# Place of the vector engine's remainders of keys and values in an eight-core state-space, attention and gated-block kernel

## Chip, cores and metric

The kernel runs on all 8 cores of one Trainium2 chip, each with 4 of the 32 images. The metric is device microseconds of the slowest core; lower is better.

## What is computed

The reference, cut to what matters here:

```python
h = _L0_tok_ref(log_dt, inv_A_real, A_imag, B_ri, x, 256)          # 32 images, 256 tokens of 256
h = concatenate([cls_tok, h], axis=1)                              # one class row ahead of each image
h = h + attn(_layernorm(h), ln_w, ln_b, Wq, Wkv, q_gamma, k_gamma, Wo)
h = h + ffn(_layernorm(h), Win, bin_, W1, b1, W2, b2, Wout, bout)

def attn(x, ...):                    # 16 heads of 64
    xn = ln_w * (x - mean) / sqrt(var + 1e-05) + ln_b
    q, k, v = xn @ Wq, *split(xn @ Wkv)
    q, k = rmsnorm(q, q_gamma, 8.0), rmsnorm(k, k_gamma, 8.0)      # per head
    return softmax(q @ k.T) @ v, joined over heads, @ Wo

def ffn(x, ...):                     # 64 gates, each a sum over 16 inner units
    s = x @ Win + bin_
    g = sum over i of relu(s * W1[i] + b1[i]) * W2[i], + b2
    return g @ Wout + bout
```

## The kernel before

A preamble (the first 65 us or so) makes the tokens. Then `image_program` works through the four images of the core, numbered 0 to 3. All engines follow one order, made by `schedule()` (line 979) and stored in `ORDER`: for each image 16 slots, one per head. In a slot an engine does its part of `attention`, then `back` (the output projection and the gated block of the image before), then `front` (projections of the next image, and the last ones of this image), then `gates` and `pre` (normalisation of a later image). The engines run their own queues in order and meet only at semaphores.

**Attention.** In slot s TensorE makes the scores of heads s and s+1 (even slots, line 1432), multiplies the turned probabilities of head s-4 with the values (line 1461) and turns the exponentials of head s-3 (line 1446). VectorE takes the maxima of head s (`max_and_bias`, two instructions of line 1783), ScalarE the exponentials of head s-1 (line 1650) and the high 16-bit part of the turned probabilities of head s-3 (line 1666). VectorE then writes the remainder of those probabilities (`copy_probs`, line 1798), which TensorE needs for its product in the next slot.

**Two parts.** Matrices are held as two 16-bit parts. TensorE leaves a result in a PSUM bank; ScalarE copies it out as the high part; VectorE subtracts that part from the bank and writes the rest, the *remainder* (line 1900 for values, 1908 for keys, two instructions, 1904 for queries).

**Front jobs.** `NEXT_FRONT` (line 917) lists the jobs of images 1 to 3, each with a slot, counted so that slot s of an image's front stands in slot s+8 of the image before or slot s-8 of the image itself. A name says what a job makes: `qt0` to `qt3` queries, `k00` to `k11` keys before their scaling, `v00` to `v11` values, `kt0` to `kt3` the keys turned, `rs0` and `rs1` the sums of squared queries (16 small matmuls, line 1524), `u` two columns for the class row, `xt` the turned tokens; `lc`, `pc` and `xb` belong to the class row of the image before. So in the slots 12 to 15 of an image stand, on TensorE: v00 and rs0; v01 and pc; kt0 and k10; xb and k11; and in the slots 0 to 6 of the next: v10 and kt1; qt2; qt3; v11 and rs1; lc and xt; k00 and kt2; k01 and kt3.

**Two banks for all of them.** The jobs take the banks 5 and 6 in turn, in the order in which they stand. Before a job TensorE waits until the job two before it has been copied out of the bank for good:

```python
front = Jobs(FRONT_ORDER, lambda i, b, name: psum[5 + i % 2], s["front_ready"], ...)
def wait_bank(self, eng, b, name):
    if self.before[b.add, name] is not None:
        image, job = self.before[b.add, name]
        self.wait_copied(eng, At(image), job)
```

For v, q and kt jobs that is VectorE's remainder, for k jobs ScalarE's copy, for the others VectorE's copy. A job that counts as copied has to come in VectorE's queue in the order of the list. So xb waits for kt0's remainder, k10 for that of v01 (in the order after the change; before, for the copy of pc), and qt2 for that of v10.

**Gates.** The gated block takes 16 steps. Step i is a relu on ScalarE (line 1745) and a multiplication on VectorE (gate(0) line 2013, gate(1) line 2015, the others line 2017), which waits for that relu. `GATE_SLOTS` puts step 0 in slot 13 of the following image, steps 1 and 2 in slots 14 and 15, 3 in slot 0 of the image after that, 4 in slot 1, 5 and 6 in slot 2, 7 in slot 3, 8 in slot 4, 9 in slot 5, 10 and 11 in slot 6. Both engines do them at the end of a slot, behind that slot's front jobs. Image 0's gates thus begin in image 1's slot 13: the change from image 0 to 1 has none, those from 1 to 2 and from 2 to 3 have them.

**VectorE's queue** in a slot, before the change: the maxima (`max_and_bias`), an output group in every fourth slot (line 1816), `copy_probs`, small steps, then the front jobs with the remainders (`front_job` called from `front_work`), the gates, and statistics of a later image (`pre_work`). At slots 0 and 8 the maxima are preceded by four small steps of lines 1831 to 1839.

Of the kernel before, what the change touches and what calls it, by code (L numbers as in the profile page):

```python
# [232 lines left out]
def preamble_program(nc, psum, wt, ins, tokens, cls):  # L233
# [5 lines left out]
    with ctx:  # L239
# [591 lines left out]
        def _(pool):  # L831
# [58 lines left out]
            for k in range(BLOCKS):  # L890
# [26 lines left out]
NEXT_FRONT = [("lc", -4, "act"), ("xt", -4, "dve"), ("k00", -3, "act"), ("k01", -2, "act"), ("qt0", 2, "dve"),  # L917
# [4 lines left out]
CLASS_JOBS = ("lc", "pc", "xb")  # L922
# [55 lines left out]
def schedule():  # L978
# [6 lines left out]
    for b in range(BATCHES):  # L985
        for slot in range(HEADS):
            order.append(("attention", b, slot))
            if b == 0 and slot in CLASS_SLOTS:
                order.append(("class", 0, CLASS_SLOTS[slot]))
            if b == BATCHES - 1:  # L990
                order.append(("rows", b, slot - ROWS_FROM))
            if b >= 2:
                order.append(("back", b - 2, HEADS + slot))
            if b >= 1:
                order.append(("back", b - 1, slot))
            order.append(("back", b, slot - HEADS))
            if b == 0 and slot in FIRST_SLOTS:
                order += [("front", f, n) for f, n in FIRST_SLOTS[slot]]
            else:
                fronts = [("front", b, slot + FRONT_SHIFT), ("front", b + 1, slot - FRONT_SHIFT)]  # L1000

                order += fronts if slot == FRONT_SHIFT - 4 else reversed(fronts)
            if b >= 2:
                order.append(("gates", b - 2, HEADS + slot))
            if b >= 1:
                order.append(("gates", b - 1, slot))
                if b + 1 < BATCHES:
                    order.append(("pre", b + 1, slot - FRONT_SHIFT))
            if b == 0 and 1 <= slot <= len(PRE_SLOTS):
                order.append(("pre", 1, PRE_SLOTS[slot - 1]))  # L1010
            if b + 2 < BATCHES:
                order.append(("pre", b + 2, slot - FRONT_SHIFT - HEADS))
# [190 lines left out]
def image_program(nc, psum, wt, tokens, cls, out):  # L1203
# [3 lines left out]
    with ctx:  # L1207
# [96 lines left out]
        def images(eng, attention, front_work, back_work, pre_work=nothing, gates=nothing, rows=nothing,  # L1304
                   directions=nothing):

            work = {"attention": attention, "front": front_work, "back": back_work, "pre": pre_work, "gates": gates,
                    "rows": lambda b, slot: rows(eng, slot), "class": lambda b, part: directions(eng, part)}
# [449 lines left out]
        def _(dve):  # L1758
# [60 lines left out]

            def attention(b, slot):  # L1820
                last = b.add == BATCHES
                started = b.add > 0
                if slot % 8 == 0 and not last:

# [14 lines left out]
                    at.did(ts(r, n, -1.0, None, ALU.mult))  # L1839
                if not last:  # L1840
                    max_and_bias(b, slot)
                if slot == AV_LAG - 1 and started:
# [91 lines left out]
            def front_work(b, slot):  # L1934
# [32 lines left out]
                for n in in_slot(FRONTS[b.add], slot, "dve"):  # L1967
                    front_job(b, n)

# [54 lines left out]

            images(dve, attention, front_work, back_work, pre_work, gates, class_rows.vector, cls.vector)

# [68 lines left out]
```

## Time and profile before

| what | value |
|---|---|
| time, median of 3 runs | 364.68 us (364.18 to 377.85) |
| the profiled execution's own time | 365.44 us |
| its span on the slowest core (core 3) | 363.7 us |
| spans of the 8 cores | 359.6 to 363.7 us |
| TensorE, VectorE, ScalarE, GpSimd busy | 82%, 80%, 66%, 35% of the span |

The span runs from the first to the last instruction of core 3; the time includes 1.7 us around it. Times in the views are microseconds from the span's start. A timeline row gives start, length, engine, line, operation, output <- inputs and shapes, and in square brackets the idle time of the engine ahead of it with what ended it. The output or input `bank` is a PSUM bank, its number left out. `i_g<-turning` is a gate, `turning<-i_inner` a relu, `i_v<-bank` on ScalarE a high part of values, on VectorE its remainder.

### The profile page before, as it was taken

The page shows a single profiled execution, that of the slowest core. Times are in us where ns is not written, and L with a number is a line of the kernel's source. Part 1 is how long each engine was busy: PE and PEld are TensorE (multiplying, and loading weights), DVE is VectorE, ACT ScalarE, POOL GpSimd, SP SyncE. Part 2 cuts the span into 40 slices and gives each one's busy share as a digit, 9 for nine tenths or more (in the row PEclk, how much of TensorE's full clock was granted, in tenths as well). Part 3 has the DMA queues.
Part 4 walks back from the last instruction along what each step waited for, and adds up shares of the span by engine and source line. Part 5 has one row for each costly group of instructions (what it writes and reads, how often), then busy time and mean ns, then how long its engine had stood idle before and what let it go on. Part 6 is the DMA issues. An engine that isn't in the chain of part 4 may idle for free.

```text
span 363.7 us, 8662 instructions; the slowest of 8 cores (359.6 to 363.7 us)
## 1 busy us (share of the span) xinstructions
PE 298.5 (82%) x3179; PEld 221.5 (61%) x3179; DVE 290.0 (80%) x869; ACT 238.4 (66%) x618; POOL 129.0 (35%) x114
## 2 busy tenths in 40 slices
PE   2696265999785789988999978889999989989865
PEld 1696253474564477665678656667776767766622
DVE  6799997653877887997877699798869998867676
ACT  4797363041976777867666888784779896567324
POOL 6599980053085043361223235212332320100020
PEclk9999999896999999999999999999999999999998
DMA  7993022640000000000000000000000000000000
GB/s 181 286 307 129 0 72 76 57 33 3 0 2 2 1 3 2 0 2 4 0 2 2 0 3 3 2 0 3 31 1 3 2 0 2 32 2 2 0 29 30
DMA packets 9105, 11.86 MB, mean 33 GB/s; under 512 B 4820, under 2 KB 7128, under 8 KB 8936
## 3 DMA queue, kind: packets, MB, share of 16 engines
q1 hardware_dynamic: 8920, 11.28, 12.3%
q8 instruction: 25, 0.41, 0.4%
q14 instruction: 16, 0.13, 0.1%
q10 hardware_dynamic: 144, 0.03, 0.0%
HBM read 9.21 MB, written 2.10 MB: 31 GB/s over the span
## 4 chain that ended last, share of the span: by engine, by line
PE 45%; DVE 21%; ACT 8%; issue 5%; POOL 3%; DVEq 0%; ACTq 0%; POOLq 0%
PE bank L1501 8%; PE bank L1573 5%; PE bank L1446 4%; PE bank L1461 4%; DVE i_scaled L1783 4%; DVE i_pt L1798 4%; PE bank L1432 4%; PE bank L1524 3%; PE bank L1515 3%; DVE i_g L2017 2%; DVE i_ss L1941 2%; PE bank L180 1%; ACT i_pt L1666 1%; ACT turning L1745 1%; ACT i_e L1650 1%
## 5 line engine op out<-in xcount | busy, mean ns | idle before, releaser
L1650 ACT ACTIVATE i_e<-bank,i_nb,i_rq 128x256 f32<-128x256 f32 x128 | 71.3, 570 | 3.4 <-DVE i_scaled L1783 3.2
L1783 DVE TENSOR_SCALAR_CACHE_REDUCE i_scaled<-bank,i_nrq,i_nru 128x256 f32<-128x256 f32 x128 | 64.2, 538 | 0.5 <-PE bank L1432 0.5
L1666 ACT ACTIVATE i_pt<-bank 128x512 f16<-128x512 f32 x64 | 38.7, 605 | 25.7 <-PE bank L1446 25.7
L1798 DVE TENSOR_TENSOR i_pt<-bank,i_pt 128x512 f16<-128x512 f32 x64 | 43.9, 686 | 11.8 <-ACT i_pt L1666 11.8
L1378 POOL TENSOR_TENSOR i_rk<-i_ss,k_half 128x16 f32<-128x16 f32 x8 | 23.2, 2904 | 79.7 <-DVE i_ss L1946 79.7
L1501 PE MATMUL bank<-k_w,i_xnt 128*128 128x512 f16 x192 | 47.7, 387 | 4.6 <-DVE i_xnt L1878 4.3
L1461 PE MATMUL bank<-i_v,i_pt 128*128 128x64 f16 x768 | 33.4, 194 | 17.1 <-DVE i_pt L1798 17.0
L1461 PEld LDWEIGHTS bank<-i_v,i_pt 128*128 128x128 f16 x768 | 27.0, 98 | 31.5 <-DVE i_pt L1798 26.0
L1446 PE MATMUL bank<-k_consts,i_e 128*128 128x128 f32 x256 | 40.6, 281 | 0.0
L1378 POOL TENSOR_TENSOR i_rq<-i_ss,k_half 128x16 f32<-128x16 f32 x8 | 23.3, 2918 | 28.8 <-DVE i_ss L1890 28.8
L1501 PEld LDWEIGHTS bank<-k_w,i_xnt 128*128 128x128 f16 x192 | 18.4, 101 | 23.4 <-ACT i_ce L1714 5.0
L1345 POOL TENSOR_TENSOR i_rstd<-i_mv,k_half 128x2 f32<-128x2 f32 x8 | 5.6, 697 | 74.9 <-DVE i_mv L1985 39.9
L1573 PE MATMUL bank<-k_wo,d_w_t 128*128 128x256 f32 x128 | 31.0, 384 | 0.0
L1432 PE MATMUL bank<-i_kt,i_qt 64*128 64x256 f16 x384 | 27.1, 275 | 1.8 <-ACT i_e L1650 1.8
L1446 PEld LDWEIGHTS bank<-k_consts,i_e 128*128 128x128 f32 x256 | 27.1, 142 | 0.2
L1650 ACT ACTIVATION_READ_ACCUMULATOR i_e<-bank,i_nb,i_rq 128x1 f32 x128 | 26.9, 210 | 0.0
L1709 ACT ACTIVATE i_sq<-bank 128x512 f32<-128x512 f32 x16 | 9.6, 598 | 24.1 <-PE bank L1501 24.1
L496 PE MATMUL bank<-t_xnc,k_w 128*128 128x1 f32 x96 | 20.6, 352 | 5.7 <-DMA k_w<-wq 5.7
L1573 PEld LDWEIGHTS bank<-k_wo,d_w_t 128*128 128x128 f32 x128 | 23.0, 190 | 3.8 <-issue 1.3
L1515 PE MATMUL bank<-i_xnt,k_w 128*128 128x256 f16 x192 | 23.3, 273 | 2.2 <-DVE i_v L1900 1.4
L496 PEld LDWEIGHTS bank<-t_xnc,k_w 128*128 128x128 f32 x96 | 20.6, 332 | 6.0 <-issue 6.0
L1432 PEld LDWEIGHTS bank<-i_kt,i_qt 64*128 64x128 f16 x384 | 16.4, 95 | 10.4 <-issue 5.8
(278 smaller groups left out, 649.9 us busy)
## 6 DMA issues: line engine op xcount, KB each, us to landing
k_w<-wkv SPq DMA_DIRECT2D x2, 1024.0 KB, 15.0
d_w_t<-wqk_t SPq DMA_DIRECT2D x1, 2048.0 KB, 22.7
k_w<-wq SPq DMA_DIRECT2D x1, 1024.0 KB, 9.4
k_wo<-wo SPq DMA_DIRECT2D x1, 1024.0 KB, 25.0
tokens<-turning SPq DMA_DIRECT2D x4, 256.0 KB, 2.1
out<-x_all SPq DMA_DIRECT2D x4, 256.0 KB, 2.2
x_all<-tokens SPq DMA_DIRECT2D x16, 48.0 KB
t_ct<-x SPq DMA_DIRECT2D x1, 512.0 KB, 6.5
```

The lines of the kernel that those rows point to most:

```text
L496: last = mm(class_cols[:, j:j + 1], wt.w[:, c, j * P:(j + 1) * P], xnc[:, c:c + 1], start=(c == 0), stop=(c == LC - 1))
L1378: pool.tensor_tensor(dst[:, :, heads_of], ss[:, which, :, heads_of], wt.half[:, 0:TT * 8].rearrange("p (t h) -> p t h", t=TT), ALU.pow).th ...
L1432: ins = mm(score_bank(b, h + half)[:, t * SEQ:(t + 1) * SEQ], qt[par][rows, i, pair, t * P:(t + 1) * P], kt[par][rows, j, pair, :], start= ...
L1446: last = tr(bank[:, lo:lo + P], e[h % EXP_BUFS][:, t, k * P:(k + 1) * P], ident[:, :])
L1461: last = mm(psum[4][:, lo:lo + DH], pt[h % 2][:, i, k, t * P:(t + 1) * P], v[b.parity][:, j, k, h * DH:(h + 1) * DH], start=(n == 0), stop ...
L1501: last = mm(bank[:, :], xnt16[:, i, c, t * P:(t + 1) * P], wt.w16[j][:, c, col:col + 512], start=(n == 0), stop=(n == 5))
L1515: last = mm(bank[:, pr * SEQ:(pr + 1) * SEQ], wt.w16[j][:, c, col:col + P], xnt16[:, i, c, :], start=(n == 0), stop=(n == 5))
L1573: mm(dst, ot[:, c, t * P:(t + 1) * P], wt.wo[:, c, :], start=(c == 0), stop=False)
L1650: run(e[h % EXP_BUFS][:, t, :], score_bank(b, h)[:, t * SEQ:(t + 1) * SEQ], ACT.Exp, scale=rq[b.parity][:, t, h:h + 1], bias=nb[:, t, h:h ...
L1666: run(pt[h % 2][:, 0, :, :].rearrange("p k q -> p (k q)"), psum[TURN_BANK][:, :], ACT.Copy).then_inc(s["phi_ready"], 1)
L1783: ts(scaled[t][:, :], score_bank(b, h)[:, t * SEQ:(t + 1) * SEQ], nrq[:, t, h:h + 1], nru[:, t, h:h + 1], ALU.mult, ALU.min, accum_out=nb[ ...
L1798: tt(lo, psum[TURN_BANK][:, :], hi, ALU.subtract).then_inc(s["pt_copied"], 1)
```

## The change

VectorE's part of `attention` is cut in two: `maxima` comes first, then `splits`, then the rest of `attention`. `splits` does the remainders of v and kt jobs of images 1 to 3 that the order before had at the end of the slot before. `front_work` leaves them out. In `NEXT_FRONT` rs0 now stands ahead of v00, pc ahead of v01 and rs1 ahead of v11, since copies must come in the list's order; that moves TensorE's matmuls of these jobs too. Remainders of queries stay where they were, and so does all of image 0's front. No instruction is added or removed.

```diff
-              ("qt1", 3, "dve"), ("u", 3, "dve"), ("v00", 4, "dve"), ("rs0", 4, "dve"), ("v01", 5, "dve"),
+              ("qt1", 3, "dve"), ("u", 3, "dve"), ("rs0", 4, "dve"), ("v00", 4, "dve"), ("pc", 5, "dve"),
...
+REMAINDERS_BEHIND = ("v0", "v1", "kt")
...
         for slot in range(HEADS):
+            order.append(("maxima", b, slot))
+            if slot or b:
+                order += [("splits", b, slot - 1 + FRONT_SHIFT), ("splits", b + 1, slot - 1 - FRONT_SHIFT)]
             order.append(("attention", b, slot))
...
-            def attention(b, slot):
-                last = b.add == BATCHES
-                started = b.add > 0
-                if slot % 8 == 0 and not last:
+            def maxima(b, slot):
+                if slot % 8 == 0:
...
-                if not last:
-                    max_and_bias(b, slot)
+                max_and_bias(b, slot)
+
+            def attention(b, slot):
+                last = b.add == BATCHES
+                started = b.add > 0
...
                 for n in in_slot(FRONTS[b.add], slot, "dve"):
-                    front_job(b, n)
+                    if not b.add or n[:2] not in REMAINDERS_BEHIND:
+                        front_job(b, n)
+
+            def splits(b, slot):
+                if 0 < b.add < BATCHES:
+                    for n in in_slot(FRONTS[b.add], slot, "dve"):
+                        if n[:2] in REMAINDERS_BEHIND:
+                            front_job(b, n)
...
+            images(dve, attention, front_work, back_work, pre_work, gates, class_rows.vector, cls.vector,
+                   maxima=maxima, splits=splits)
```

VectorE's queue of image 1 from the middle of slot 14 to the middle of slot 15, before:

```order
L1809 RECIPROCAL i_rinv<-i_den 128x2x4
L1908 SCALAR_TENSOR_TENSOR i_kt<-bank,k_gam,i_kt 128x256 x2
L2015 TENSOR_SCALAR i_g<-turning,k_cols 128x128
L1769 BN_STATS i_bn<-x_all 128x6 x2
L1771 MEMSET i_carrier 128x1
L1773 BN_AGGR i_mv<-i_bn 128x2 x2
L1926 TENSOR_SCALAR i_mv<-i_mv 128x2
L1783 TENSOR_SCALAR i_scaled,i_nb<-bank,i_nrq,i_nru 128x256 x2
L1816 TENSOR_TENSOR d_w_t<-bank,i_rinv 128x2x256
L1798 TENSOR_TENSOR i_pt<-bank,i_pt 128x512
```

and now (lines are some 4 to 12 higher in the changed file):

```order
L1813 RECIPROCAL i_rinv<-i_den 128x2x4
L2027 TENSOR_SCALAR i_g<-turning,k_cols 128x128
L1773 BN_STATS i_bn<-x_all 128x6 x2
L1775 MEMSET i_carrier 128x1
L1777 BN_AGGR i_mv<-i_bn 128x2 x2
L1931 TENSOR_SCALAR i_mv<-i_mv 128x2
L1787 TENSOR_SCALAR i_scaled,i_nb<-bank,i_nrq,i_nru 128x256 x2
L1913 SCALAR_TENSOR_TENSOR i_kt<-bank,k_gam,i_kt 128x256 x2
L1820 TENSOR_TENSOR d_w_t<-bank,i_rinv 128x2x256
L1802 TENSOR_TENSOR i_pt<-bank,i_pt 128x512
```

The remainder of kt0 (`i_kt<-bank`) has moved behind gate(1) (`i_g<-turning`), the statistics and the maxima of slot 15, ahead of the output group and the probabilities' remainder.

VectorE's queue at the change from slot 0 to slot 1 of image 2, before:

```order
L1946 TENSOR_SCALAR i_ss<-i_ss,k_rms_scale 128x2x8
L1900 TENSOR_TENSOR i_v<-bank,i_v 128x512
L1908 SCALAR_TENSOR_TENSOR i_kt<-bank,k_gam,i_kt 128x256 x2
L2017 SCALAR_TENSOR_TENSOR i_g<-turning,k_cols,i_g 128x128
L1783 TENSOR_SCALAR i_scaled,i_nb<-bank,i_nrq,i_nru 128x256 x2
L1798 TENSOR_TENSOR i_pt<-bank,i_pt 128x512
L1804 TENSOR_TENSOR i_den<-i_esum,i_ecls 128x8
L1904 TENSOR_TENSOR i_qt<-bank,i_qt 128x512
```

and now:

```order
L1951 TENSOR_SCALAR i_ss<-i_ss,k_rms_scale 128x2x8
L2029 SCALAR_TENSOR_TENSOR i_g<-turning,k_cols,i_g 128x128
L1787 TENSOR_SCALAR i_scaled,i_nb<-bank,i_nrq,i_nru 128x256 x2
L1905 TENSOR_TENSOR i_v<-bank,i_v 128x512
L1913 SCALAR_TENSOR_TENSOR i_kt<-bank,k_gam,i_kt 128x256 x2
L1802 TENSOR_TENSOR i_pt<-bank,i_pt 128x512
L1808 TENSOR_TENSOR i_den<-i_esum,i_ecls 128x8
L1909 TENSOR_TENSOR i_qt<-bank,i_qt 128x512
```

The remainders of v10 and kt1 stood ahead of gate(3); now they stand behind it and behind the maxima of slot 1.

TensorE's queue in slot 12 of image 1, from the gated block's input matmuls to the product of slot 13, before:

```order
L1624 MATMUL bank<-turning,k_w_in 64x128 x4
L1501 MATMUL bank<-k_w_0,i_xnt 128x512
L1501 MATMUL bank<-k_w_1,i_xnt 128x512
L1501 MATMUL bank<-k_w_0,i_xnt 128x512 x2
L1501 MATMUL bank<-k_w_1,i_xnt 128x512
L1501 MATMUL bank<-k_w_0,i_xnt 128x512
L1524 MATMUL bank<-k_consts,i_qsq 128x2 x8
L1461 MATMUL bank<-i_v,i_pt 128x64 x12
```

and now:

```order
L1628 MATMUL bank<-turning,k_w_in 64x128 x4
L1528 MATMUL bank<-k_consts,i_qsq 128x2 x8
L1505 MATMUL bank<-k_w_0,i_xnt 128x512
L1505 MATMUL bank<-k_w_1,i_xnt 128x512
L1505 MATMUL bank<-k_w_0,i_xnt 128x512 x2
L1505 MATMUL bank<-k_w_1,i_xnt 128x512
L1505 MATMUL bank<-k_w_0,i_xnt 128x512
L1465 MATMUL bank<-i_v,i_pt 128x64 x12
```

The job rs0 (`i_qsq`) has moved ahead of the job v00 (the five rows above it before).

## Rows read from the trace of the kernel before

**Rows 1.** Busy time per engine in one window; then clock, DMA share, GB/s:
```profile
core 3: us, PE busy (x) PEld busy (x) DVE busy (x) ACT busy (x) POOL busy (x), PEclk, DMA share, GB/s
193.00:257.00 64.00, 56.77 (x584) 42.53 (x584) 55.03 (x178) 48.94 (x136) 19.29 (x13) 1.00 0.02 6
```
**Rows 2.** Waits between 129 and 320 us: total us, times, longest:
```profile
PE bank L1461 <- DVE i_pt L1798: 11.3, 18, 1.7
...
DVE i_kt L1908 <- ACT i_kt L1700: 6.4, 8, 1.6
DVE i_v L1900 <- ACT i_v L1685: 6.2, 6, 1.4
```
**Rows 3.** Timeline of TensorE, change from image 1 to 2: rs0, v01, pc, k10, xb, product, qt2:
```profile
196.78 1.84 PE L1524 MATMUL bank<-k_consts,i_qsq 128*128 128x2 f32 x16
...
199.74 1.46 PE L1501 MATMUL bank<-k_w,i_xnt 128*128 128x512 f16 x6
201.12 0.61 PE L1544 MATMUL bank<-k_consts,i_cp 16*128 16x16 f32 x4
...
204.13 1.46 PE L1501 MATMUL bank<-k_w,i_xnt 128*128 128x512 f16 x6
...
206.31 1.07 PE L1552 MATMUL bank<-i_cpt,i_xn 128*128 128x16 f32 x8
...
210.76 0.52 PE L1461 MATMUL bank<-i_v,i_pt 128*128 128x64 f16 x12 [1.32 <-DVE i_pt L1798]
...
215.56 1.49 PE L1515 MATMUL bank<-i_xnt,k_w 128*128 128x256 f16 x12 [0.46 <-DVE i_v L1900]
```
**Rows 4.** Timeline of ScalarE, the same stretch: v01, relu(2), probabilities, v10, relu(3), relu(7):
```profile
201.23 0.60 ACT L1685 ACTIVATE i_v<-bank 128x512 f16<-128x512 f32 x1 [0.65 <-PE bank L1501]
...
209.68 0.49 ACT L1745 ACTIVATE turning<-i_inner,k_cols 128x128 f32<-128x128 f32 x1
...
211.79 0.60 ACT L1666 ACTIVATE i_pt<-bank 128x512 f16<-128x512 f32 x1 [0.43 <-PE bank L1446]
...
213.52 0.60 ACT L1685 ACTIVATE i_v<-bank 128x512 f16<-128x512 f32 x1 [0.65 <-PE bank L1501]
...
214.73 0.50 ACT L1745 ACTIVATE turning<-i_inner,k_cols 128x128 f32<-128x128 f32 x1
...
225.00 0.48 ACT L1745 ACTIVATE turning<-i_inner,k_cols 128x128 f32<-128x128 f32 x1
```
**Rows 5.** Timeline of VectorE, the same stretch, slot 12 of image 1 to slot 5:
```profile
197.68 0.69 DVE L1900 TENSOR_TENSOR i_v<-bank,i_v 128x512 f16<-128x512 f32 x1 [1.37 <-ACT i_v L1685]
...
205.38 0.88 DVE L1908 SCALAR_TENSOR_TENSOR i_kt<-bank,k_gam,i_kt 128x256 f16<-128x256 f32 x2 [0.48 <-ACT i_kt L1700]
207.13 0.28 DVE L2015 TENSOR_SCALAR i_g<-turning,k_cols 128x128 f32<-128x128 f32 x1 [0.87 <-ACT turning L1745]
...
208.49 0.54 DVE L1783 TENSOR_SCALAR_CACHE_REDUCE i_scaled<-bank,i_nrq,i_nru 128x256 f32<-128x256 f32 x1
...
209.42 0.69 DVE L1816 TENSOR_TENSOR d_w_t<-bank,i_rinv 128x512 f32<-128x512 f32 x1
...
211.39 0.34 DVE L2017 SCALAR_TENSOR_TENSOR i_g<-turning,k_cols,i_g 128x128 f32<-128x128 f32 x1
...
214.82 0.68 DVE L1900 TENSOR_TENSOR i_v<-bank,i_v 128x512 f16<-128x512 f32 x1
...
216.20 0.34 DVE L2017 SCALAR_TENSOR_TENSOR i_g<-turning,k_cols,i_g 128x128 f32<-128x128 f32 x1
...
226.77 0.34 DVE L2017 SCALAR_TENSOR_TENSOR i_g<-turning,k_cols,i_g 128x128 f32<-128x128 f32 x1
...
235.21 0.88 DVE L1908 SCALAR_TENSOR_TENSOR i_kt<-bank,k_gam,i_kt 128x256 f16<-128x256 f32 x2 [1.36 <-ACT i_kt L1700]
```
**Rows 6.** Timeline of VectorE, change from image 0 to 1: kt0 and kt2:
```profile
142.89 0.88 DVE L1908 SCALAR_TENSOR_TENSOR i_kt<-bank,k_gam,i_kt 128x256 f16<-128x256 f32 x2 [0.48 <-ACT i_kt L1700]
...
171.04 0.88 DVE L1908 SCALAR_TENSOR_TENSOR i_kt<-bank,k_gam,i_kt 128x256 f16<-128x256 f32 x2 [1.63 <-ACT i_kt L1700]
```
**Rows 7.** Busy time per engine late in the program, columns as in rows 1:
```profile
350.00:355.00 5.00, 2.62 (x15) 1.09 (x16) 3.80 (x14) 2.32 (x7) 1.27 (x1) 0.85 0.15 52
```

More of the change, by code:

```diff
@@ L1304, in images @@
         def images(eng, attention, front_work, back_work, pre_work=nothing, gates=nothing, rows=nothing,
-                   directions=nothing):
-            work = {"attention": attention, "front": front_work, "back": back_work, "pre": pre_work, "gates": gates,
+                   directions=nothing, maxima=nothing, splits=nothing):
+            work = {"maxima": maxima, "splits": splits, "attention": attention, "front": front_work, "back": back_work, "pre": pre_work, "gates": gates,
                     "rows": lambda b, slot: rows(eng, slot), "class": lambda b, part: directions(eng, part)}
@@ L2023, in gates @@
                         tt(g[0][:, :], g[0][:, :], g[1][:, :], ALU.add).then_inc(s["gates_ready"], 1)
-            images(dve, attention, front_work, back_work, pre_work, gates, class_rows.vector, cls.vector)
+            images(dve, attention, front_work, back_work, pre_work, gates, class_rows.vector, cls.vector,
+                   maxima=maxima, splits=splits)
 def tower(nc, ins, out):
```

6 rows, old and new, of the table NEXT_FRONT are left out of this document.

## The prediction

> **What bounds the kernel now.** I read the busy time of a steady image first, then the table of waits over the three images' worth of slots in which the moved instructions lie, then the timelines of TensorE, ScalarE and VectorE through one change of image. In the 64 us of [rows 1] TensorE is busy for 56.8 and VectorE for 55.0: neither is full, so the time is set by how the engines wait for each other. [Rows 2] shows the waits that the change is about: between 129 and 320 us VectorE stands idle 6.4 us ahead of the remainders of keys and 6.2 us ahead of those of values (8 and 6 waits), each time for ScalarE's high part. TensorE in turn waits 11.3 us for the remainders of the probabilities. By this table alone, 24 remainders in a later place should win time. The timelines say what else hangs on them: a remainder is the last read of bank 5 or 6, and the job after next may not start until it is done. In [rows 3] the job xb starts at 206.31; the remainder of kt0, which frees its bank, runs in [rows 5] from 205.38 for 0.88, that is until 206.26. The bank is handed over within 0.05 us. The same holds for qt2 at 215.56, which already waits 0.46 us for the remainder of v10 (214.82 + 0.68 = 215.50).
>
> **The change part by part.** No instruction is added or taken away; all costs are waits. Each remainder of v and kt of images 1, 2 and 3 (8 each, 24 in all) goes behind the two maxima of the next slot. A pair of maxima takes 0.93 us of VectorE (208.49 to 209.42 in [rows 5]), but what counts is everything ahead of it in VectorE's queue: the rest of the old slot, and there gate(i), which waits for relu(i), the last work of ScalarE in that slot.
>
> I follow the change from image 1 to 2 in this trace's times, keeping every duration.
> - Slot 12: rs0 now stands before v00. It takes 1.84 us in its row, about 1.7 until the next matmul ([rows 3], 196.78). So v00's high part and its remainder come 1.7 later: 197.68 becomes 199.4, done 200.1. Before v01 now stands pc as well, which took 0.55 (its row, 201.12, is 0.61 long), from 199.74 to 200.3. So v01 starts at 200.3 instead of 199.74.
> - Slots 13 and 14: v01's high part followed 1.49 after its start and took 0.60 (201.23 in [rows 4]); a relu behind it takes 0.49 (its row at 209.68), less 0.1 of overlap. Now this gives gate(0) at 202.8, the maxima behind it 0.27 later at 203.1, v01's remainder 0.93 later at 204.0, and 0.74 later the bank of k10: 204.74 against 204.13, 0.6 late.
> - Slot 15: gate(1), 207.13, waits for relu(1) behind k10, so it is 0.6 late too, and so are the maxima: 208.49 becomes 209.1. Behind them kt0's remainder starts at 210.03 (before: 205.38), ends 0.88 later, and xb starts at 210.96 against 206.31. TensorE stands still for more than 4 us, with k11 and the scores of the next image queued behind xb. Of this it had 1.32 to give, its wait ahead of 210.76.
> - Slot 0: behind xb come k11, its two copies and relu(2) on ScalarE: 209.68 less 206.31 is 3.37, and 0.53 later gate(2) can run. So gate(2) is at 214.86 against 211.39: 3.47 late, with the maxima behind it.
> - Slot 1: from relu(2) at 209.68 to relu(3) at 214.73 ScalarE took 5.05, of which 0.43 and 0.65 were idle ([rows 4]). Without these, and less some 0.2, since queued instructions overlap by about 0.1 where an idle stood, 3.75 are left: gate(3) comes at 218.6 against 216.20, 2.4 late. The maxima follow, then v10's remainder 0.93 later, then 0.74 later qt2: 220.53 against 215.56, **5.0 late**. VectorE waits for qt2 itself (its remainder was not moved), so the loop is 5.0 late from here.
> - Slot 3: rs1 now stands before v11, so relu(7) comes another 1.7 later. It ended at 225.48 and gate(7) ran at 226.77 ([rows 4, 5]): about 1.25 of room. Cost 0.45 (between 0 and 1.7; I take the rows' own gap).
> - Slots 5 to 7: the waits ahead of kt2 (1.36 at 235.21) and kt3 go, but gate(9), right behind, needs relu(9) of the same ScalarE queue, which comes straight after kt2's high part. So only about 0.5 is won, and 0.79 (the pair, start to start) goes ahead of the probabilities' remainder instead. I take +0.4 for both (between -2.7, if the 1.36 and at most as much at kt3 were won whole, and +0.8).
>
> That is 5.0 + 0.45 + 0.4 = **5.8 us for image 2**. The change to image 3 repeats the chain with the same jobs, gates and relus, so I take 5.8 again. The change to image 1 has no gates on its way. Its kt0 remainder ran at 142.89 after a wait of 0.48 [rows 6]. Without the wait it could start at 142.4; now the statistics of a later image (about 1.2, from gate(1) at 207.13 to 208.49 less the gate) and the maxima (0.93) go ahead: 144.5, so xb is 1.6 late. Some 0.4 of that TensorE has to give, which leaves the probabilities 1.2 late; the maxima ahead of v10's remainder add 0.93, so 2.1. Then the wait of 1.63 ahead of kt2 (171.04) is really won, less the 0.79 that moves behind: **+1.3** (between -1.6, if nothing but that wait counted, and +2.1).
>
> The sum is 1.3 + 5.8 + 5.8 = 12.9 us on the profiled execution's own 365.44, hence 378.3. The median of the runs shown, 364.68, is 0.76 lower, so I forecast 377.6. Between the images the slots 7 to 11 hold no moved instruction; TensorE and VectorE take turns there (11.3 us of waits for the probabilities in [rows 2]), so I expect no give-back there.
>
> The bounds: for images 2 and 3 at least the 3.47 of gate(2) less those 2.7, 0.75 each; at most 5.8 plus the whole 1.7 of rs1, 7.5 each. With image 1 that is -0.1 to 17.1, so 364.6 to 381.8 on the median.
>
> A rule weighed. [Rows 5] show VectorE's idle ahead of kt0 (0.48) and kt2 (1.36). The Trainium skill's Perfetto Trace Analysis, Identifying the Most-Contended Engine, says to take the engine with the highest occupancy and improve that one first; VectorE's gaps would be the target, and by it the change gains (the first rival). Against it stands the same page's Matmuls section: independent matmul groups should rotate through banks so that the copying-out of one overlaps the matmuls of the next. With two banks that rotation is what the handover at 206.26 and 206.31 shows, and holding a bank over a whole slot breaks it; by this rule the result is slower. The first would give rival 1's 352 to 358, the second a time like my sum's; the trace bears out the second at that one handover.
>
> **The rivals.**
> 1. *The idle is won* (faster). VectorE does the remainders where it used to wait, xb and qt2 find enough other work ahead of them on TensorE. For it: the 12.6 us of waits in [rows 2]. Against it: the handovers with 0.05 us of room. All of it would give 364.7 - 12.6 = 352.1, half of it 358.4. It decides as long as xb starts less than 1.2 us later than before: relu(2) ended at 210.17 and gate(2) ran at 211.39, so that much passes unnoticed. Chance 0.05.
> 2. *Gain and loss cancel.* The stall at xb is real but is made up by the waits that go (4.2 us an image on average, 12.6 over three) and by TensorE's own waits for the probabilities. Then 12.9 less most of 12.6, some 365 to 370, in the middle 367. For it: image 1 comes out nearly so in my sum. Against it: gate(1) to gate(4) run only when ScalarE has done the job that TensorE could not start. Chance 0.12.
> 3. *The clock falls in the new gaps.* Late in the program TensorE works 2.62 of 5 us and the granted clock's mean is 0.85 there [rows 7]. If each of the four long gaps (at xb and qt2, images 2 and 3) cost 2 us more through matmuls at 1.2 GHz, about 385. Against it: the wait of 1.32 leaves the clock at 1.00 in [rows 1]; no row has a gap of 4 us amid full work. Chance 0.08.
> 4. That the change does not do what it says: the order shows all 24 moved, so I give it nothing.
>
> **How the numbers follow.** My forecast 377.6 has 0.75; the rivals 0.05, 0.12 and 0.08. The range takes in a good part of the bounds' lower half and most of rival 3: 369.5 to 383. A measurement of this kernel can tell a change from none at about 2%, here 7.3 us: faster needs less than 357.4, slower more than 372.0. Slower has my 0.75, of which I leave 0.03 to sums that end below 372, and rival 3: 0.80. Same has rival 2, those 0.03 and the weaker half of rival 1: 0.17. Faster 0.03.
>
> **What would show it.** In the profile of the changed kernel TensorE should wait some 4 us for VectorE's kt0 remainder ahead of xb (line 1556 there), on the way to images 2 and 3, and 2 to 3 us ahead of qt2 for that of v10. VectorE's waits ahead of v and kt remainders should be nearly gone, and in their place its gates should wait 1 to 2 us each for ScalarE's relu, most of all gate(1), gate(2) and, through rs1, gate(7). An image should last some 6 us longer from image 1's slot 12 on; image 1 itself about 1 us. I am wrong if xb starts right behind the transposes of slot 15 as before, if the gates don't wait, or if the slots 7 to 11 get shorter by what the others lose.

## The result and the profile after

The changed kernel took 386.06 us (median of 4 runs, 385.34 to 396.95), against 364.18 to 377.85 for the kernel before, run four times in the same comparison: slower, with a ratio of 1.0587 [1.0541, 1.0633]. The forecast was 377.6, its range ended at 383.0. The profiled execution took 386.57 us, its span on the slowest core (core 4) is 384.8, 21.1 more than before's 363.7.

On the chips of the experiments most cores of every kernel, that of before included, showed a mean granted clock near 0.89, so beside each ratio stands **d**, the median span of the cores whose clock was 0.94 or more, less that of before's cores of this kind on the same chip (360.9 to 361.5 us there). By this measure the changed kernel, run again on one of these chips, has d = +20.0 us.

Waits of the changed kernel between 129 and 320 us: total us, times, longest, as in [rows 2]:

```profile
DVE i_g L2029 <- ACT turning L1749: 12.7, 9, 3.9
...
PE bank L1556 <- DVE i_kt L1913: 8.0, 3, 3.9
...
PE bank L1465 <- DVE i_pt L1802: 6.4, 7, 1.3
PE bank L1519 <- DVE i_v L1905: 6.2, 3, 2.5
...
DVE i_g L2027 <- ACT turning L1749: 4.7, 2, 2.4
...
DVE i_v L1905 <- ACT i_v L1689: 2.6, 3, 0.9
```

VectorE's waits ahead of the remainders are nearly gone: that for keys has no row any more, that for values fell from 6.2 to 2.6. In their place VectorE waits 4.7 us at gate(1) (line 2027) and 12.7 at the gates from gate(2) on (line 2029), and TensorE 8.0 us ahead of xb (line 1556) and 6.2 ahead of qt2 (line 1519), three times each, once per change of image. The wait for the probabilities' remainder shrank from 11.3 to 6.4, so not all of the new waits add to the time.

TensorE at the change from image 1 to 2 (start, length, engine, line, operation; idle ahead in square brackets), to be laid beside [rows 3]:

```profile
206.40 1.47 PE L1505 MATMUL bank<-k_w,i_xnt 128*128 128x512 f16 x6 [0.42 <-DVE i_v L1905]
...
212.63 1.06 PE L1556 MATMUL bank<-i_cpt,i_xn 128*128 128x16 f32 x8 [3.94 <-DVE i_kt L1913]
213.54 2.42 PE L1505 MATMUL bank<-k_w,i_xnt 128*128 128x512 f16 x6
215.89 1.46 PE L1436 MATMUL bank<-i_kt,i_qt 64*128 64x256 f16 x12
...
223.73 2.42 PE L1519 MATMUL bank<-i_xnt,k_w 128*128 128x256 f16 x12 [2.46 <-DVE i_v L1905]
226.08 1.46 PE L1436 MATMUL bank<-i_kt,i_qt 64*128 64x256 f16 x12
```

The two stalls stand where the prediction put them. But look at the lengths behind them. Six matmuls of 512 columns took 1.46 in [rows 3]; k11, the same six, takes 2.42 here, and so does qt2 (1.49 in [rows 3]). The twelve of the scores take 1.46 us; further down rows of undisturbed scores read 0.83. The clock says the same (busy time per engine, then clock, DMA share, GB/s; columns as in [rows 1], which had 1.00 throughout; a clock of 1.00 is 2.4 GHz, 0.50 is 1.2):

```profile
158.00:166.00 8.00, 8.00 (x54) 5.41 (x53) 4.21 (x15) 2.63 (x10) 3.22 (x2) 0.58 0.00 0
162.00:166.00 4.00, 4.00 (x33) 2.53 (x31) 1.62 (x5) 1.80 (x7) 1.58 (x1) 0.50 0.00 0
196.00:210.00 14.00, 12.27 (x122) 8.69 (x120) 7.69 (x27) 9.65 (x28) 2.91 (x1) 1.00 0.00 1
210.00:220.00 10.00, 7.37 (x54) 4.35 (x55) 6.86 (x27) 4.58 (x13) 0.70 (x1) 0.83 0.01 2
220.00:228.00 8.00, 5.54 (x59) 3.78 (x57) 5.05 (x15) 5.11 (x14) 4.94 (x3) 0.79 0.00 0
```

VectorE in the same stretch (gate(1), maxima, kt0, gate(2), gate(3), v10), to be laid beside [rows 5]:

```profile
209.40 0.29 DVE L2027 TENSOR_SCALAR i_g<-turning,k_cols 128x128 f32<-128x128 f32 x1 [2.35 <-ACT turning L1749]
210.76 0.54 DVE L1787 TENSOR_SCALAR_CACHE_REDUCE i_scaled<-bank,i_nrq,i_nru 128x256 f32<-128x256 f32 x1
...
211.70 0.87 DVE L1913 SCALAR_TENSOR_TENSOR i_kt<-bank,k_gam,i_kt 128x256 f16<-128x256 f32 x2
...
217.50 0.35 DVE L2029 SCALAR_TENSOR_TENSOR i_g<-turning,k_cols,i_g 128x128 f32<-128x128 f32 x1 [2.96 <-ACT turning L1749]
...
221.79 0.35 DVE L2029 SCALAR_TENSOR_TENSOR i_g<-turning,k_cols,i_g 128x128 f32<-128x128 f32 x1 [0.76 <-ACT turning L1749]
...
222.99 0.69 DVE L1905 TENSOR_TENSOR i_v<-bank,i_v 128x512 f16<-128x512 f32 x1
```

The remainder of kt0 follows gate(1) and the maxima without a wait of its own; its wait has become gate(1)'s 2.35 us, and the one at gate(2), 2.96, is the stall at xb come back by way of ScalarE.

Image 1 has a low stretch too, though no wait above 1.29 stands ahead of it on that change of image (TensorE, slot 3 of image 1: product, rs1, v11, scores):

```profile
157.20 0.52 PE L1465 MATMUL bank<-i_v,i_pt 128*128 128x64 f16 x12 [1.17 <-DVE i_pt L1802]
...
158.03 2.28 PE L1528 MATMUL bank<-k_consts,i_qsq 128*128 128x2 f32 x16
160.17 2.72 PE L1505 MATMUL bank<-k_w,i_xnt 128*128 128x512 f16 x6
162.83 1.46 PE L1436 MATMUL bank<-i_kt,i_qt 64*128 64x256 f16 x12
```

Here a wait of 1.17 is followed by rs1, sixteen matmuls of two columns each, and it is behind these that v11 takes 2.72. In the old list v11 stood first.

### The profile page after: what moved, and what is told of

Its sections match the earlier page's. It is cut to its first block, busy times and chain, and to the rows that moved or that the text cites. A ratio compares the mean times of both kernels' runs of the same rounds, so it can differ in the third digit from the quotient of the medians.

```text
span 384.8 us, 8662 instructions; the slowest of 8 cores (378.1 to 384.8 us)
## 1 busy us (share of the span) xinstructions
PE 313.0 (81%) x3179; PEld 228.1 (59%) x3179; DVE 290.4 (75%) x869; ACT 238.0 (62%) x618; POOL 128.8 (33%) x114
## 4 chain that ended last, share of the span: by engine, by line
PE 48%; DVE 20%; ACT 10%; issue 7%; POOL 3%; DMA 1%; ACTq 0%; DVEq 0%; POOLq 0%; SPq 0%
PE bank L1505 11%; PE bank L1577 6%; PE bank L1450 4%; PE bank L1465 4%; PE bank L1436 4%; DVE i_scaled L1787 4%; PE bank L1528 4%; PE bank L1519 4%; DVE i_pt L1802 3%; ACT i_e L1654 2%; ACT turning L1749 2%; DVE i_g L2029 2%; PE bank L1579 1%; DVE i_kt L1913 1%; PE bank L1556 1%
## 5 line engine op out<-in xcount | busy, mean ns | idle before, releaser
L1505 PE MATMUL bank<-k_w,i_xnt 128*128 128x512 f16 x192 | 52.2, 415 | 5.6 <-DVE i_xnt L1883 4.3
L1465 PEld LDWEIGHTS bank<-i_v,i_pt 128*128 128x128 f16 x768 | 28.3, 100 | 27.8 <-DVE i_pt L1802 19.0
L1465 PE MATMUL bank<-i_v,i_pt 128*128 128x64 f16 x768 | 34.6, 197 | 12.4 <-DVE i_pt L1802 12.1
L1577 PE MATMUL bank<-k_wo,d_w_t 128*128 128x256 f32 x128 | 32.4, 397 | 0.0
L1436 PE MATMUL bank<-i_kt,i_qt 64*128 64x256 f16 x384 | 30.5, 299 | 1.8 <-ACT i_e L1654 1.8
L1519 PE MATMUL bank<-i_xnt,k_w 128*128 128x256 f16 x192 | 24.8, 283 | 7.0 <-DVE i_v L1905 6.2
L2029 DVE SCALAR_TENSOR_TENSOR i_g<-turning,k_cols,i_g 128x128 f32<-128x128 f32 x56 | 18.2, 346 | 13.1 <-ACT turning L1749 12.8
L1436 PEld LDWEIGHTS bank<-i_kt,i_qt 64*128 64x128 f16 x384 | 17.8, 102 | 16.0 <-issue 10.2
L1689 ACT ACTIVATE i_v<-bank 128x512 f16<-128x512 f32 x16 | 9.6, 598 | 26.4 <-PE bank L1505 26.4
```

The lines of the kernel that those rows point to most:

```text
L1436: ins = mm(score_bank(b, h + half)[:, t * SEQ:(t + 1) * SEQ], qt[par][rows, i, pair, t * P:(t + 1) * P], kt[par][rows, j, pair, :], start= ...
L1465: last = mm(psum[4][:, lo:lo + DH], pt[h % 2][:, i, k, t * P:(t + 1) * P], v[b.parity][:, j, k, h * DH:(h + 1) * DH], start=(n == 0), stop ...
L1505: last = mm(bank[:, :], xnt16[:, i, c, t * P:(t + 1) * P], wt.w16[j][:, c, col:col + 512], start=(n == 0), stop=(n == 5))
L1519: last = mm(bank[:, pr * SEQ:(pr + 1) * SEQ], wt.w16[j][:, c, col:col + P], xnt16[:, i, c, :], start=(n == 0), stop=(n == 5))
L1577: mm(dst, ot[:, c, t * P:(t + 1) * P], wt.wo[:, c, :], start=(c == 0), stop=False)
L2029: ins = nc.vector.scalar_tensor_tensor(acc[:, :], term[:, :], wt.w2[:, i:i + 1], acc[:, :], ALU.mult, ALU.add)
```

## The experiments

**Theory.** Banks 5 and 6 are held over a gate and the maxima, so TensorE waits at xb and qt2, some 13 us as summed; on top of that the matmuls behind these waits run at 1.2 GHz. **Rivals:** the clock falls beside the path, so the waits are all of the loss; the new list makes the loss; every moved remainder costs alike.

### The list alone, and the parts of the list

The kernel before with the new list, then with either half of it:

```diff
-("v00", 4, "dve"), ("rs0", 4, "dve"), ("v01", 5, "dve"), ("pc", 5, "dve"), ... ("v11", 11, "dve"), ("rs1", 11, "dve"),
+("rs0", 4, "dve"), ("v00", 4, "dve"), ("pc", 5, "dve"), ("v01", 5, "dve"), ... ("rs1", 11, "dve"), ("v11", 11, "dve"),
```

> Before, with the new order of NEXT_FRONT alone: rs0 ahead of v00, pc ahead of v01, rs1 ahead of v11 on TensorE, all remainders in their old place. Theory (banks held over the gate and the maxima): the list alone costs 0.5 to 2 us, ratio to before 1.000 to 1.006, no stall of 4 us at xb. Rival (the order on TensorE costs it): most of the loss is here, ratio 1.03 to 1.06.

Measured: 1.0127 [1.0083, 1.0171], d = +4.8. Both missed: more than my theory gave the list, far less than the whole.

> The kernel before with rs1 ahead of v11 alone, no remainder moved. The list as a whole cost 4 to 5 us where the prediction had 0.45 an image. Theory (relu(7) queues behind v11's high part, which comes the 1.7 us of rs1 later, and the room there is smaller than I read): most of it is here, 2.5 to 4 us, ratio 1.006 to 1.011. Rival (it lies at slots 12 and 13, with rs0 and pc): 0 to 1 us, ratio 0.999 to 1.003.

> The kernel before with rs0 ahead of v00 and pc ahead of v01 alone, no remainder moved. Theory: 0.6 us of delay at k10, absorbed for the most part, 0 to 1.5 us in all, ratio 0.999 to 1.004. Rival (see the run on rs1): 2.5 to 4 us, ratio 1.006 to 1.011.

Measured: rs1 ahead of v11 1.0076 [1.0033, 1.0118], d = +4.7; rs0 and pc ahead 1.0044 [1.002, 1.0068], d = +1.2. So rs1 is the larger part, but the reason that I gave, relu(7) behind a later v11, is only a small part of it on the core shown here. TensorE of the kernel with rs1 first (core 0, mean clock 0.971), in slot 3 of image 1 and of image 2:

```profile
154.75 0.52 PE L1461 MATMUL bank<-i_v,i_pt 128*128 128x64 f16 x12 [1.74 <-DVE i_pt L1798]
...
155.59 1.85 PE L1524 MATMUL bank<-k_consts,i_qsq 128*128 128x2 f32 x16
157.29 1.46 PE L1501 MATMUL bank<-k_w,i_xnt 128*128 128x512 f16 x6
...
218.96 0.52 PE L1461 MATMUL bank<-i_v,i_pt 128*128 128x64 f16 x12 [1.75 <-DVE i_pt L1798]
219.32 0.63 PE L1446 MATMUL bank<-k_consts,i_e 128*128 128x128 f32 x4
219.79 2.75 PE L1524 MATMUL bank<-k_consts,i_qsq 128*128 128x2 f32 x16
222.39 2.72 PE L1501 MATMUL bank<-k_w,i_xnt 128*128 128x512 f16 x6
225.05 1.46 PE L1432 MATMUL bank<-i_kt,i_qt 64*128 64x256 f16 x12
```

No wait was added. In image 2 rs1 itself, sixteen matmuls like those of rs0 with 1.84 in [rows 3], takes 2.75, v11 2.72 and the scores 1.46: the clock fell with the small matmuls behind the wait and is 0.50 from 221 to 227 us. In image 1, behind as long a wait, it did not fall. What the fall costs can be read from the first maxima of slot 8 on VectorE in the images 1, 2 and 3 of this core:

```profile
177.19 0.54 DVE L1783 TENSOR_SCALAR_CACHE_REDUCE i_scaled<-bank,i_nrq,i_nru 128x256 f32<-128x256 f32 x1
...
245.59 0.54 DVE L1783 TENSOR_SCALAR_CACHE_REDUCE i_scaled<-bank,i_nrq,i_nru 128x256 f32<-128x256 f32 x1
...
303.84 0.54 DVE L1783 TENSOR_SCALAR_CACHE_REDUCE i_scaled<-bank,i_nrq,i_nru 128x256 f32<-128x256 f32 x1
```

From image 1 to 2, with the fall, that is 68.40 us, 3.2 more than the 65.17 of the kernel before (its rows stand further down). From 2 to 3 rs1 took 1.85 and v11 1.46, and it is 58.25 against 57.87: the 0.4 more is all that the later relu(7) can have cost there.

### Which remainders

The changed kernel, first with two remainders put back, then with the old list and one group moved at a time (the test then compares the whole name of a job): kt0, then v10 and kt1, then kt2 and kt3 (the second piece shows the first of these).

```diff
-                    if not b.add or n[:2] not in REMAINDERS_BEHIND:
+                    if not b.add or n[:2] not in REMAINDERS_BEHIND or n in ("kt0", "v10"):
...
-REMAINDERS_BEHIND = ("v0", "v1", "kt")
+REMAINDERS_BEHIND = ('kt0',)
```

> The changed kernel with the remainders of kt0 and v10 back in their old place; 18 of 24 stay moved. Theory (kt0 holds the bank of xb, v10 that of qt2): both stalls go, and the slow clock behind them; what is left is rs0, rs1 and the 0.8 us ahead of the probabilities, ratio 0.995 to 1.015. Rival (all remainders cost alike, by standing ahead of the probabilities' remainder): three quarters of the loss stay, ratio 1.04 to 1.05.

> The changed kernel with the old list and the remainder of kt0 alone moved (3 of 24). Theory: xb waits some 4 us for it at the changes to images 2 and 3, gate(2) comes 3 to 4 us late, and the matmuls behind run at 1.2 GHz: 8 to 12 us, ratio 1.022 to 1.033. Rival (all remainders cost alike): an eighth of the loss, ratio 1.005 to 1.01.

> The changed kernel with the old list and the remainders of v10 and kt1 alone moved (6 of 24). Theory: qt2 waits for v10's remainder behind gate(3) and the maxima, 1.5 to 2.5 us an image and some slow matmuls: 4 to 8 us, ratio 1.01 to 1.022. Rival (kt0 alone makes the stall, v10 is late only as its consequence): ratio 0.995 to 1.005.

> The changed kernel with the old list and the remainders of kt2 and kt3 alone moved (6 of 24). Theory: nothing on TensorE waits for their banks soon, the wait of 1.4 to 1.6 us at kt2 goes and 0.8 us ahead of the probabilities comes, ratio 0.994 to 1.005. Rival (VectorE's idle there is won): ratio 0.98 to 0.99. Rival (what stands ahead of the probabilities costs whatever it is): ratio 1.01 to 1.02.

Measured: kt0 and v10 in place 1.0192 [1.0132, 1.0253], d = +6.7; kt0 alone 1.0225 [1.0148, 1.0303], d = +9.7; v10 and kt1 alone 1.009 [1.0046, 1.0133], d = +3.2; kt2 and kt3 alone 0.9999 [0.9961, 1.0038], d = +1.3. That all cost alike falls: 3 of the 24 remainders make half of the loss. The first run came out above my theory's range; 4.8 us of its 6.7 is what the list alone costs. The third came out below my 4 to 8 us: on three of the four cores of its trace with a mean clock of 0.94 or more the clock is 1.00 between 129 and 320 us, so the slow matmuls that I had counted in are missing there. The parts add up to 4.8 + 9.7 + 3.2 + 1.3 = 19.0 of the 20.0 of the whole; the remainders of v00, v01 and v11 (9 of the 24) were not moved by themselves. Taking away the waits at kt2 and kt3 won nothing.

### The whole on one chip with its parts

The changed kernel as it is.

> The changed kernel itself, beside the three above on one chip, so that its parts are compared with the whole there. The parts so far (list 4.6, kt0 9.7, v10 and kt1 3.1, kt2 and kt3 1.3 us on cores with a clock of 0.955 or more) add up to 18.7 us; if they add without an interaction the changed kernel's cores of that kind stand 18 to 20 us above before's, ratio 1.047 to 1.06. If the parts hid each other or fed each other on the chip of the first comparison alone, it is below 1.04 or above 1.065.

Measured: 1.0539 [1.0514, 1.0565], d = +20.0. The parts hold within 1.0 us.

### The gates ahead of the front jobs

In `schedule()`, on the changed kernel and on the one before:

```diff
+            if b >= 2:
+                order.append(("gates", b - 2, HEADS + slot))
+            if b >= 1:
+                order.append(("gates", b - 1, slot))
             if b == 0 and slot in FIRST_SLOTS:
...
-            if b >= 2:
-                order.append(("gates", b - 2, HEADS + slot))
             if b >= 1:
-                order.append(("gates", b - 1, slot))
```

> The changed kernel with the gates of every slot ahead of the front jobs on both engines, so that relu(i) no longer queues behind the copies of k10, k11 and v and gate(i) runs early. Theory: kt0's remainder in slot 15 no longer waits behind a gate that waits for k10's copy (2.35 us of idle at gate(1)), so the stall at xb shrinks from 3.9 to some 1.5 us, the 2.96 us at gate(2) goes, and a half of the loss goes: ratio 1.02 to 1.035. Rival (the maxima and statistics ahead of the remainder set the stall, gates only fill the time): ratio 1.05 to 1.06.

> The kernel before, its remainders and list untouched, with the gates ahead of the front jobs in every slot. Theory: the gates cost much only where a bank is held by a remainder that stands behind them; here none is, so little changes, ratio 0.99 to 1.005. Rival (VectorE's waits at the gates are on the path in the kernel before too): ratio 0.96 to 0.985.

Measured: on the changed kernel 1.0215 [0.9997, 1.0433], d = +6.1; on the kernel before 0.9983 [0.9948, 1.0018], d = +0.3. The interval of the first is wide, d is clear: 14 of 20 us go, more than the half that I had expected. TensorE of it, on core 0:

```profile
206.53 1.06 PE L1557 MATMUL bank<-i_cpt,i_xn 128*128 128x16 f32 x8 [1.68 <-DVE i_kt L1914]
207.45 1.46 PE L1506 MATMUL bank<-k_w,i_xnt 128*128 128x512 f16 x6
208.83 0.83 PE L1437 MATMUL bank<-i_kt,i_qt 64*128 64x256 f16 x12
```

The stall at xb shrank from 3.94 to 1.68, and behind it k11 and the scores keep 1.46 and 0.83. The same reordering is worth nothing where no bank is held: the gates cost only because kt0's remainder stood behind a gate that waited for work behind the previous bank.

### The gaps filled

Matmuls on weights into bank 7, whose results nobody reads, put where TensorE waits: ahead of xb (14, for image 1 4) and of qt2 (9, 4); with kt0 alone moved, ahead of xb; with rs1 first, 7 behind qt3 of image 2; and at last all of these in the changed kernel (5 and 3 behind qt3 of images 1 and 2).

```diff
+                if 0 < b.add < BATCHES and name in FILLERS:
+                    turned, n = FILLERS[name]
+                    back.wait_copied(pe, At(b.add - 1), turned)
+                    keep_clock(psum[7], n[b.add])
                 front.wait_bank(pe, b, name)
...
+                if name == "qt3" and b.add in BEHIND_QT3:
+                    back.wait_copied(pe, At(b.add - 1), "ot2")
+                    keep_clock(psum[7], BEHIND_QT3[b.add])
```

> The changed kernel with matmuls on weights, whose results nobody reads, put on TensorE into the gaps ahead of xb (14 for images 2 and 3, 4 for image 1) and ahead of qt2 (9, 9 and 4). Theory (waits of some 13 us, and on top some 8 us of matmuls at 1.2 GHz behind the gaps): the waits stay, k11, the scores and qt2 take their old lengths (1.46, 0.83, 1.49 us) again, 6 to 9 us less than the changed kernel, ratio to before 1.033 to 1.042. Rival (the clock falls beside the path, waits are the whole loss): the time of the changed kernel or more, ratio 1.055 to 1.065.

> The kernel with the remainder of kt0 alone moved and the gap ahead of xb filled with matmuls on weights (14, 14 and 4). Theory (the wait is some two thirds of that part's 9.5 us, the slower matmuls behind the gap the rest): 6 to 7.5 us above before, ratio 1.015 to 1.019. Rival (the clock falls beside the path): 9 to 10 us, ratio 1.022 to 1.026.

> rs1 ahead of v11 alone, as before, and 7 matmuls on weights on TensorE behind qt3 of image 2, in the wait of 1.75 us ahead of slot 3's product. Theory (the small matmuls of rs1 behind a wait let the clock fall, and v11 and the scores pay): on cores with a clock of 0.94 or more rs1 takes 1.84 and v11 1.46 us again there, 0.5 to 2 us above before in place of 4.7, ratio of all fast runs 0.999 to 1.004. Rival (the place of v11 behind rs1 costs it, through ScalarE's queue): 4 to 5 us above before.

> The changed kernel with the gaps at xb and qt2 filled as before, and 5 matmuls behind qt3 of image 1 and 3 of image 2. Theory: cores with a clock of 0.94 or more gain 1.5 to 3 us on the 14.3 us above before that the first filling left, so 11.5 to 13 us above before, ratio 1.028 to 1.038: that is the size of the waits alone. Rival (rs1 costs nothing in the changed kernel beyond the first filling): 14 to 15 us above before.

Measured: xb and qt2 filled 1.0455 [1.0311, 1.0598], d = +14.5, so 5.5 of 20.0 come back, a little less than the 6 to 9 expected. So the rival by which the clock falls beside the path is out. kt0 alone, filled: 1.0204 with an interval too wide to use, d = +6.8 for 9.7. rs1 first, filled: 381.49 us beside 378.21 for before, d = +3.3 for 4.7, where I had expected 0.5 to 2 and the rival 4 to 5; cores below a clock of 0.92 show no gain at all, 2.2 us above before's with the filling and without. All gaps filled: 390.79 beside 378.21, d = +13.3, a little above the 11.5 to 13 expected. For these last two no interval is on record.

The last one's trace has cores on which TensorE works at 1.00 all through the stretch, core 2 among them (filling, xb, k11, scores):

```profile
203.68 3.19 PE L1425 MATMUL bank<-k_w 128*128 128x512 f16 x14
207.79 1.06 PE L1562 MATMUL bank<-i_cpt,i_xn 128*128 128x16 f32 x8 [0.92 <-DVE i_kt L1922]
208.70 1.46 PE L1511 MATMUL bank<-k_w,i_xnt 128*128 128x512 f16 x6
210.09 0.83 PE L1438 MATMUL bank<-i_kt,i_qt 64*128 64x256 f16 x12
```

Busy time and clock between 129 and 320 us, first in the changed kernel (core 4), then in this one (core 2):

```profile
129.00:320.00 191.00, 165.69 (x1602) 121.44 (x1602) 143.31 (x460) 129.53 (x360) 53.28 (x32) 0.93 0.01 3
...
129.00:320.00 191.00, 177.43 (x1753) 128.87 (x1752) 151.58 (x493) 134.23 (x374) 52.50 (x31) 1.00 0.01 3
```

The wait is still there (3.19 of filling and 0.92 idle), the slow matmuls are not. So this core shows the waits without the clock in that stretch. How long an image is can be read from the first maxima of slot 8 in the images 0 to 3 on VectorE, first in the kernel before (core 3):

```profile
120.22 0.54 DVE L1783 TENSOR_SCALAR_CACHE_REDUCE i_scaled<-bank,i_nrq,i_nru 128x256 f32<-128x256 f32 x1
...
180.43 0.54 DVE L1783 TENSOR_SCALAR_CACHE_REDUCE i_scaled<-bank,i_nrq,i_nru 128x256 f32<-128x256 f32 x1
...
245.60 0.54 DVE L1783 TENSOR_SCALAR_CACHE_REDUCE i_scaled<-bank,i_nrq,i_nru 128x256 f32<-128x256 f32 x1
...
303.47 0.54 DVE L1783 TENSOR_SCALAR_CACHE_REDUCE i_scaled<-bank,i_nrq,i_nru 128x256 f32<-128x256 f32 x1
```

In the changed kernel (core 4):

```profile
118.02 0.55 DVE L1787 TENSOR_SCALAR_CACHE_REDUCE i_scaled<-bank,i_nrq,i_nru 128x256 f32<-128x256 f32 x1
...
181.91 0.54 DVE L1787 TENSOR_SCALAR_CACHE_REDUCE i_scaled<-bank,i_nrq,i_nru 128x256 f32<-128x256 f32 x1
...
254.92 0.54 DVE L1787 TENSOR_SCALAR_CACHE_REDUCE i_scaled<-bank,i_nrq,i_nru 128x256 f32<-128x256 f32 x1
...
323.76 0.55 DVE L1787 TENSOR_SCALAR_CACHE_REDUCE i_scaled<-bank,i_nrq,i_nru 128x256 f32<-128x256 f32 x1
```

In the changed kernel with all gaps filled (core 2):

```profile
115.25 0.54 DVE L1796 TENSOR_SCALAR_CACHE_REDUCE i_scaled<-bank,i_nrq,i_nru 128x256 f32<-128x256 f32 x1
...
177.06 0.54 DVE L1796 TENSOR_SCALAR_CACHE_REDUCE i_scaled<-bank,i_nrq,i_nru 128x256 f32<-128x256 f32 x1
...
247.63 0.54 DVE L1796 TENSOR_SCALAR_CACHE_REDUCE i_scaled<-bank,i_nrq,i_nru 128x256 f32<-128x256 f32 x1
...
311.50 0.54 DVE L1796 TENSOR_SCALAR_CACHE_REDUCE i_scaled<-bank,i_nrq,i_nru 128x256 f32<-128x256 f32 x1
```

The differences between these starts:

| from image to image | before | changed | longer | filled | longer | predicted |
|---|---|---|---|---|---|---|
| 0 to 1 | 60.21 | 63.89 | 3.7 | 61.81 | 1.6 | 1.3 |
| 1 to 2 | 65.17 | 73.01 | 7.8 | 70.57 | 5.4 | 5.8 |
| 2 to 3 | 57.87 | 68.84 | 11.0 | 63.87 | 6.0 | 5.8 |
| sum | | | 22.5 | | 13.0 | 12.9 |

Core 4 is the slowest of the changed kernel. The medians over its eight cores are 62.42, 74.03 and 66.12, which is 2.2, 8.8 and 8.2 longer than the medians before, some 19 in sum. The sums of the filled kernel's cores 2 to 5, those with a mean clock of 0.94 or more, are 13.0 to 13.5 longer.

In the first row the filled kernel's 1.6 is not all wait. On its core 2 the clock is 0.50 from 115 to 118 us, where this interval begins. On cores 4 and 5, which don't have this stretch, the interval is 60.81 and 60.82, only 0.6 longer than before. Core 5 of the kernel before has such a stretch there as well, and 61.27 for 60.21. So the waits at the change to image 1 are nearer 0.6 than the predicted 1.3.

## Why the prediction was wrong

The direction and the waits held, the size did not. The step that failed is the one stated as "keeping every duration": the matmuls behind the new gaps, and those behind rs1, ran at 1.2 GHz, which cost 6.7 us or more (d = +20.0 as changed, +13.3 with the gaps filled). That is the third rival, priced at about 385 and given a chance of 0.08; it came on top of the forecast's waits. That its price lies near the measured 386.06 is luck in part: it counted the four long gaps of images 2 and 3 alone, and in the changed kernel the clock also fell behind rs1 in image 1.

- **The held bank.** At the change to image 2 the changed kernel is 1.48 later at slot 12 already (maxima of slot 8: 181.91 less 180.43). Less that, k10 is 0.79 late (predicted 0.6), xb starts at 211.15 (210.96) and has waited 3.94 ("more than 4"). Up to here no duration had changed on this core. On the way to image 3, which the prediction took as the same again, the wait there is 2.77, the rest of the 8.0 of the table of waits after 3.94 and 1.28.
- **gate(2).** Predicted 3.47 late, measured 217.50 less 1.48 less the 211.39 of [rows 5]: 4.63. Of the 1.16 too much, 0.97 is k11, 2.42 for 1.45. Here the clock enters the chain.
- **qt2.** Predicted 5.0 late, measured 223.73 - 1.48 - 215.56 = 6.7; behind it qt2 and the scores add 0.9 and 0.6 by their own lengths.
- **Image 1.** Predicted +1.3 and at most +2.1. Measured +3.7 on core 4 and +2.2 as the median of the cores, but only +0.6 where the gaps are filled and the clock stays at 1.00. So the waits were summed too high here, and the low stretch at rs1 took the time beyond the bound.
- **rs1.** Predicted 0.45 an image, at most 1.7. Alone it costs d = +4.7. On core 0 of its trace image 3, where the clock stayed up, is 0.4 longer, as predicted; image 2 is 3.2 longer, and there the lengths of rs1, v11 and the scores grew by 0.9, 1.3 and 0.6. So on this core the clock is the larger part. Filling the wait of image 2 brought back 1.4 of 4.7 at best. That filling stood in image 2 alone, and its trace has no core with a mean clock of 0.94 or more; why it brought no more stays open.
- **kt2 and kt3.** Predicted +0.4 each for images 2 and 3, and for image 1 the wait of 1.63 won, less 0.79: about nothing over three images. Measured d = +1.3. So no gain from the wait of 1.63 shows: like the 1.36 in image 2, it was off the path.
- **The sum.** Waits 12.9 predicted; with the gaps filled 13.0 to 13.5 by the images, d = +13.3 over all. That close an agreement is luck in part, as 1.0 of core 2's 13.0 is the low stretch at 115 us. The missing term is the rest, 20.0 - 13.3 = 6.7 us. It is a bound from below: a filled gap may itself delay the job behind it a little, and on cores 4 and 5 of the filled kernel v11 of image 2 still takes 2.72. Of the 8.5 us by which the forecast was low, the clock is thus 6.7 or more and the waits 0.4. Most of the rest goes with the time being that of the slowest core: its span grew by 21.1, the median of the eight spans by 19.4 (from 361.1 to 380.5).

The range was too narrow for the same reason. Its bounds moved the waits only, and the third rival was weighed by the wait of 1.32 that leaves the clock at 1.00 in [rows 1], a gap a third as long as the 4 us that the sum itself had just put in. The kernel before also has a helper, `keep_clock`, that puts matmuls on weights into two other places; that sign was not weighed. The Trainium skill's TensorE: Matmul & The Clock Gate, A second HAM failure mode: psum-queue depth-cycling, describes a kernel in which short idles between groups of matmuls, as these go round the PSUM banks, let the clock swing between its levels and cost throughput. The 2.72 of v11 behind rs1, after waits of 1.17 and 1.75, agrees with it.

## What to carry to other kernels

When a wait moves onto TensorE, price it twice: the wait, and the matmuls behind it at 1.2 GHz, whose lengths can be taken from any row at that level. The second price is not certain: on the way to image 2 all eight cores of the changed kernel paid it behind their wait of 3.94, but behind waits of 1.2 to 2.8 it was paid in some places and not in others. An in-order queue that holds a bank should not stand behind an instruction that needs the bank's next user: here the gates' place cost 14 us with the banks held and nothing without. An engine's idle time ahead of a step is no gain until a row shows that something waits for that step.

## What was not expected of the hardware

The order of two jobs behind one and the same wait can decide on the clock. In the kernel before TensorE waits 1.75 us in slot 3 of image 2, then v11 takes 1.46 and rs1 1.84; on all eight cores that is so in this image and, behind 1.74, in image 1. With rs1 ahead the wait of image 2 is 1.75 again, but rs1 takes 2.75 and v11 2.72, though TensorE has no further idle between them. It need not happen: in image 1 of the same core, behind a wait of 1.74, rs1 took 1.85 and v11 1.46. What tells the two images apart is not shown.

And matmuls of 512 columns that compute nothing, 14 of them put into a wait of 3.94, made the kernel faster (d = +6.8 for +9.7 with kt0 alone moved): work added on the busiest engine won time. Where its rows can be read at a clock of 1.00, with all gaps filled, what followed the wait ran at 2.4 GHz again.
